# A graph network's aggregation: one transfer a step, step numbers read in eights, scalar columns weighted on VectorE

### What does this kernel compute?

```python
ex = jnp.exp(a - amax[dst])
den = jax.ops.segment_sum(ex, dst, num_segments=n)
alpha = ex / (den[dst] + 1e-16)
...
hs = (m2_s @ Ws_vlin).reshape(e, H, AS_)                                        # 4 heads x 16
hv = jnp.einsum('ecx,cd->edx', m2_v, Wv_vlin).reshape(e, H, AV, 3)              # 4 heads x 8 x 3
h = jnp.concatenate([hs, hv.reshape(e, H, AV * 3)], axis=-1)
agg = jax.ops.segment_sum(alpha * h, dst, num_segments=n)
```

### Which lines change?

The destinations of all edges are laid out by the host as one table of 128 x 1,616 integers, which SyncE loads once, in the softmax stage; the step's transfer of indices is gone. SyncE, ScalarE and VectorE read eight step numbers at a time into registers, at every eighth step; GpSimd and TensorE read none. For VectorE the block numbers stand two places later in their table, so that both readings fall on the same step. The multiply of the 64 scalar columns moves from GpSimd to VectorE; ScalarE writes the `ex` that it needs into one of two places in PSUM (`shares`), with one activation more. `weighted` becomes two semaphores.

```diff
+LOADS = -(-STEPS // 8) * 8
+LATER = 2
...
+                sp.dma_start(g["dst_of"][:, :], io["dst_of"]).then_inc(g["dst_in"], 16)
...
+def eight(nc, kind, table, at, most):
+
+    _, values = nc.values_load_multi_w_load_instructions(table[0:1, bass.ds(at.n, 8)], engines=[kind], min_val=0, max_val=most)
+    return values
...
+        shares = [banks[5 + u][:, 0:4 * H].rearrange("p (k h) -> p k h", k=4) for u in range(2)]
...
                 def body(t):
-
-                    step_loads(sp, t, g["step_s"], ((weighted, t.n - 7), (hot_done, t.n - 7)),
-                               ((idx[t.slot8][:, :], io["eidx"], loaded[t.slot8]),
-                                (val[t.slot8][:, :, :].rearrange("p k c -> p (k c)"), g["h_dram"], loaded[t.slot8])))
+                    if t.slot8 == 0:
+                        s[:] = eight(nc, ENG.SP, g["step_s"], t, SUPER - 1)
+                    wait(sp, scalars_done, t.n - 7)
+                    wait(sp, vectors_done, t.n - 7)
+                    sp.dma_start(val[t.slot8][:, :, :].rearrange("p k c -> p (k c)"),
+                                 g["h_dram"][bass.ds(s[t.slot8], 1)].rearrange("a p c -> (a p) c")).then_inc(loaded[t.slot8], 16)
...
-                    s = pool.value_load(g["step_s"][0:1, bass.ds(t.n, 1)], min_val=0, max_val=SUPER - 1)
-                    ex = g["alpha"][:, bass.ds(4 * s, 4), :]
-                    pool.wait_ge(loaded[t.slot8], 32 * (t.eighth + 1))
+                    pool.wait_ge(loaded[t.slot8], 16 * (t.eighth + 1))
                     wait(pool, summed, t.n - 3)
-                    pool.tensor_tensor(exval[t.slot4][:, :, 0:CS].rearrange("p k (h c) -> p k h c", h=H),
-                                       val[t.slot8][:, :, 0:CS].rearrange("p k (h c) -> p k h c", h=H),
-                                       ex.unsqueeze(3).to_broadcast([P, 4, H, AS]), ALU.mult)
                     pool.wait_ge(ex_done, t.n + 1)
...
-                    s = act.value_load(g["step_s"][0:1, bass.ds(t.n, 1)], min_val=0, max_val=SUPER - 1)
-                    ex = g["alpha"][:, bass.ds(4 * s, 4), :]
-                    wait(act, weighted, t.n - 3)
+                    if t.slot8 == 0:
+                        s[:] = eight(nc, ENG.Activation, g["step_s"], t, SUPER - 1)
+                    ex = g["alpha"][:, bass.ds(4 * s[t.slot8], 4), :]
+                    wait(act, vectors_done, t.n - 3)
+                    wait(act, scalars_done, t.n - 1)
                     wait(act, summed, t.n - 3)
+                    act.activation(shares[t.slot], ex, ACT.Copy)
...
                 def body(m):
+                    if m.slot8 == 0:
+                        if m.inside(STEPS):
+                            s[:] = eight(nc, ENG.DVE, g["step_s"], m, SUPER - 1)
+                        b[:] = eight(nc, ENG.DVE, g["step_b"], m, BLOCKS - 1)
                     t = m
                     if t.inside(STEPS):
-                        dve.wait_ge(loaded[t.slot8], 32 * (t.eighth + 1))
                         wait(dve, summed, t.n - 3)
                         dve.scalar_tensor_tensor(hot[t.slot4][:, :, :], iota.unsqueeze(1).to_broadcast([P, 4, P]),
                                                  g["block128"][:, bass.ds(t.n, 1)],
-                                                 idx[t.slot8][:, 4:8].unsqueeze(2).to_broadcast([P, 4, P]),
+                                                 dst_of[:, bass.ds(4 * s[t.slot8], 4)].unsqueeze(2).to_broadcast([P, 4, P]),
                                                  ALU.add, ALU.is_equal).then_inc(hot_done, 1)
-                    t = m + -2
+                        dve.wait_ge(loaded[t.slot8], 16 * (t.eighth + 1))
+                        dve.wait_ge(ex_done, t.n + 1)
+                        dve.tensor_tensor(exval[t.slot4][:, :, 0:CS].rearrange("p k (h c) -> p k h c", h=H),
+                                          val[t.slot8][:, :, 0:CS].rearrange("p k (h c) -> p k h c", h=H),
+                                          shares[t.slot].unsqueeze(3).to_broadcast([P, 4, H, AS]), ALU.mult).then_inc(scalars_done, 1)
+                    t = m + -LATER
                     if t.inside(STEPS):
-                        b = dve.value_load(g["step_b"][0:1, bass.ds(t.n, 1)], min_val=0, max_val=BLOCKS - 1)
-                        there = agg[:, bass.ds(b, 1), :].rearrange("p a c -> p (a c)")
+                        there = agg[:, bass.ds(b[m.slot8], 1), :].rearrange("p a c -> p (a c)")
                         dve.wait_ge(summed, t.n + 1)
                         wait(dve, added, t.n)
                         dve.tensor_tensor(there, there, banks[t.slot4][:, 0:W], ALU.add).then_inc(added, 1)
...
                     pe.wait_ge(hot_done, t.n + 1)
-                    pe.wait_ge(weighted, t.n + 1)
+                    pe.wait_ge(scalars_done, t.n + 1)
+                    pe.wait_ge(vectors_done, t.n + 1)
```

More of the change, by code:

```diff
@@ L110, in gnn @@
         block128 = top.enter_context(nc.sbuf_tensor("block128", [P, STEPS], F32))
-        step_s = top.enter_context(nc.sbuf_tensor("step_s", [P, STEPS], I32))
-        step_b = top.enter_context(nc.sbuf_tensor("step_b", [P, STEPS], I32))
+        step_s = top.enter_context(nc.sbuf_tensor("step_s", [P, LOADS], I32))
+        step_b = top.enter_context(nc.sbuf_tensor("step_b", [P, LOADS + 8], I32))
         yy = top.enter_context(nc.sbuf_tensor("yy", [P, 4 * SUPER], F32))
@@ L129, in gnn @@
                 attention_edges(nc, g)
+                g["dst_of"] = upper.enter_context(nc.sbuf_tensor("dst_of", [P, 4 * SUPER], I32))
+                g["dst_in"] = upper.enter_context(nc.semaphore("dst_in"))
                 segment_softmax(nc, g)
@@ L288, in _ @@
                 dve.tensor_scalar(g["block128"][:, :], b_f[:, :], float(P), None, ALU.mult)
-                dve.tensor_copy(g["step_s"][:, :], s_f[:, :])
-                dve.tensor_scalar(g["step_b"][:, :], b_f[:, :], float(BLOCKS - 1), None, ALU.min)
+                dve.tensor_copy(g["step_s"][:, 0:STEPS], s_f[:, :])
+                dve.memset(g["step_s"][:, STEPS:LOADS], 0)
+                dve.tensor_scalar(g["step_b"][:, LATER:LATER + STEPS], b_f[:, :], float(BLOCKS - 1), None, ALU.min)
+                dve.memset(g["step_b"][:, 0:LATER], 0)
+                dve.memset(g["step_b"][:, LATER + STEPS:LOADS + 8], 0)
                 for c, (a, z) in enumerate(EARLY0):
@@ L890, in step_loads @@
         sp.dma_start(out, src[bass.ds(s, 1)].rearrange("a p c -> (a p) c")).then_inc(sem, 16)
+def eight(nc, kind, table, at, most):
+    _, values = nc.values_load_multi_w_load_instructions(table[0:1, bass.ds(at.n, 8)], engines=[kind], min_val=0, max_val=most)
+    return values
 def attention_aggregate(nc, g):
-    w, banks, io, agg = g["w"], g["banks"], g["io"], g["agg"]
+    w, banks, io, agg, dst_of = g["w"], g["banks"], g["io"], g["agg"], g["dst_of"]
     W = C + H
+    ENG = mybir.EngineType
     with ExitStack() as ctx:
@@ L903, in sem @@
             return ctx.enter_context(nc.semaphore(f"ag_{name}"))
-        idx = [sb(f"idx{u}", [P, 8], I32) for u in range(8)]
         val = [sb(f"val{u}", [P, 4, C]) for u in range(8)]
@@ L909, in attention_aggregate @@
         loaded = [sem(f"loaded{u}") for u in range(8)]
-        zeroed, hot_done, weighted, ex_done, summed, added = (sem(x) for x in (
-            "zeroed", "hot_done", "weighted", "ex_done", "summed", "added"))
+        zeroed, hot_done, scalars_done, vectors_done, ex_done, summed, added = (sem(x) for x in (
+            "zeroed", "hot_done", "scalars_done", "vectors_done", "ex_done", "summed", "added"))
         iota = banks[4][:, 0:P]
+        shares = [banks[5 + u][:, 0:4 * H].rearrange("p (k h) -> p k h", k=4) for u in range(2)]
         with nc.Block() as block:
@@ L916, in _ @@
             def _(sp):
+                s = []
                 def body(t):
-                    step_loads(sp, t, g["step_s"], ((weighted, t.n - 7), (hot_done, t.n - 7)),
-                               ((idx[t.slot8][:, :], io["eidx"], loaded[t.slot8]),
-                                (val[t.slot8][:, :, :].rearrange("p k c -> p (k c)"), g["h_dram"], loaded[t.slot8])))
+                    if t.slot8 == 0:
[4 more added lines that the diff above has]
+                                 g["h_dram"][bass.ds(s[t.slot8], 1)].rearrange("a p c -> (a p) c")).then_inc(loaded[t.slot8], 16)
                 loop(sp, body, 0, STEPS, STEPS)
@@ L937, in body @@
                                        wide[t.slot4][:, :, :].unsqueeze(3).to_broadcast([P, 4, 3 * H, AV]), ALU.mult)\
-                        .then_inc(weighted, 1)
+                        .then_inc(vectors_done, 1)
                 loop(pool, body, 0, STEPS, STEPS)
@@ L957, in _ @@
                 dve.wait_ge(zeroed, 1)
+                dve.wait_ge(g["dst_in"], 16)
+                s, b = [], []
                 def body(m):
+                    if m.slot8 == 0:
+                        if m.inside(STEPS):
```

(9 more changed lines are left out.)

### What did one profiled run look like?

How to read it: one execution, slowest core, us unless ns; L and a number is a source line. 1 busy time by engine, 2 the same in 40 slices (tenths; PEclk the granted TensorE clock), 3 DMA queues, 4 the chain that set the end, 5 groups by cost and what they waited for, 6 DMA issues and landing times. The chain is left out here.

```text
span 8251.5 us, 202673 instructions
## 1 busy us (share of the span) xinstructions
PE 7093.6 (86%) x48227; PEld 5907.2 (72%) x48227; DVE 7556.1 (92%) x18614; ACT 5166.3 (63%) x17382; POOL 5565.4 (67%) x5953
## 2 busy tenths in 40 slices
PE   6899999999999999999999477779888888888888
PEld 4888888888888888888888366666555555555556
DVE  5999999999999999999999655554999999999999
ACT  2666666666666666666666311113777777777776
POOL 2777777777777777777776177771777777777773
PEclk5999999999999999999999799995999999999999
DMA  3443344434343344333333266651333333333332
GB/s 104 108 108 105 106 105 105 106 106 106 106 105 106 105 106 105 105 105 105 105 105 96 64 178 177 177 155 39 93 92 88 89 89 89 89 89 89 88 89 59
DMA packets 854751, 855.52 MB, mean 104 GB/s; under 512 B 478992, under 2 KB 636560, under 8 KB 854160
## 3 DMA queue, kind: packets, MB, share of 16 engines
q0 software_dynamic: 241920, 413.20, 20.6%
q1 hardware_dynamic: 612176, 437.39, 18.7%
q10 hardware_dynamic: 576, 4.01, 0.1%
HBM read 705.56 MB, written 148.44 MB: 103 GB/s over the span
## 5 line engine op out<-in xcount | busy, mean ns | idle before, releaser
L1219 POOL DMA_INDIRECT agg<-tab_conv,ce_idx x1808 | 1708.7, 945 | 867.7 <-issue 620.0
L464 POOL DMA_INDIRECT ae_gsrc<-tab_src,ae_idx x1616 | 1533.8, 949 | 748.3 <-issue 460.8
L467 POOL DMA_INDIRECT ae_gdst<-tab_dst,ae_idx x1616 | 1645.3, 1018 | 540.4 <-issue 538.9
L1308 PE MATMUL psum<-ce_prod,ce_plain 128*128 128x384 f32 x3616 | 1539.5, 507 | 328.6 <-DVE ce_prod L1281 275.6
L1293 ACT ACTIVATE ce_prod<-ce_raw,ce_y 128x64 f32<-128x64 f32 x5424 | 1464.4, 333 | 0.0
L1291 ACT ACTIVATE ce_prod<-ce_raw,ce_y 128x160 f32<-128x160 f32 x1808 | 753.1, 417 | 515.0 <-DVE ce_raw L1240 515.0
L709 ACT ACTIVATE ae_second_t<-psum 128x512 f32<-128x512 f32 x1212 | 731.7, 604 | 504.8 <-PE psum L619 499.0
L1310 PEld LDWEIGHTS psum<-ce_prod,ce_plain 128*128 128x128 f32 x3616 | 687.6, 190 | 479.4 <-issue 1.2
L1308 PEld LDWEIGHTS psum<-ce_prod,ce_plain 128*128 128x128 f32 x3616 | 546.9, 191 | 475.6 <-DVE ce_plain L1269 343.5
L627 PE MATMUL psum<-pack_sb,ae_first_t 128*128 128x200 f32 x3232 | 850.1, 345 | 2.2 <-ACT ae_first_t L705 2.0
L985 PE MATMUL psum<-ag_exval,ag_hot 128*128 128x164 f32 x3616 | 615.1, 314 | 236.6 <-issue 128.4
(11 more groups left out here) (215 smaller groups left out, 19916.9 us busy)
## 6 DMA issues: line engine op xcount, KB each, us to landing
ag_val<-h_dram SPq DMA_DIRECT2D x452, 320.0 KB, 3.2
h_dram<-ae_hout SPq DMA_DIRECT2D x404, 320.0 KB
agg<-in_query SPq DMA_DIRECT2D x452, 128.0 KB
ae_rin<-in_rin SPq DMA_DIRECT2D x404, 128.0 KB
agg<-tab_conv,ce_idx POOLq DMA_INDIRECT x1808
ae_gsrc<-tab_src,ae_idx POOLq DMA_INDIRECT x1616
ae_gdst<-tab_dst,ae_idx POOLq DMA_INDIRECT x1616
ag_idx<-in_eidx SPq DMA_DIRECT2D x452, 4.0 KB, 2.6
```

The source lines that it names most:

```text
L464: pool.indirect_dma_start(gsrc[t.slot4][:, k, :], None, g["tab_src"], bass.IndirectOffsetOnAxis(ap=idx[t.slot4][:, k:k + 1], axis=0))\
L467: pool.indirect_dma_start(gdst[t.slot4][:, k, :], None, g["tab_dst"], bass.IndirectOffsetOnAxis(ap=idx[t.slot4][:, 4 + k:5 + k], axis=0))\
L1219: pool.indirect_dma_start(node[t.slot8][:, k, :], None, g["tab_conv"], bass.IndirectOffsetOnAxis(ap=idx[t.slot8][:, k:k + 1], axis=0))\
L1308: pe.matmul(b_a[t.slot], plain[t.slot4][:, k, :], prod[t.slot][:, k, 96:480], start=(k == 0), stop=False, skip_group_check=True)
```

### How fast was the old version?

| | before |
|---|---|
| time, median of 3 executions (lowest to highest) | 8252.48 us (8251.33 to 8253.95) |
| profiled execution: its time, its span | 8253.35 us, 8251.5 us |
| PE, DVE, ACT, POOL busy over the span | 86%, 92%, 63%, 67% |
| mean granted TensorE clock, share of full speed | 0.968 |
| first weighting of the aggregation on POOL | 4700.9 us |
| PE, DVE, ACT, POOL busy from 5000 to 5100 us, within it | 72.5, 57.3, 18.6, 76.1 us |
| DMA share and rate in the same 100 us | 0.63, 177 GB/s |

### Faster or slower?

The kernel now needs 1.6% more time.

| | before | after |
|---|---|---|
| time, median of 8 executions (lowest to highest) | 8253.4 us (8251.33 to 8257.71) | 8381.86 us (8380.99 to 8382.79) |
| ratio to before, 95% interval | | 1.0155 (1.0144 to 1.0166) |
| profiled execution: its time, its span | 8253.35 us, 8251.5 us | 8378.07 us, 8375.9 us |
| mean granted TensorE clock | 0.968 | 0.946 |
| first instruction of POOL behind the aggregation | 5545.4 us | 5673.0 us |

The kernel became 1.55% slower, by 128 us. The aggregation begins at the same time as before (POOL's first weighting at 4699.5 us against 4700.9) and ends 127.6 us later, so the whole loss lies in this stage.

What follows compares the result with a forecast made beforehand. TensorE was to bound the aggregation at 1.51 us a step, matmuls 1.38 plus a handover, against 1.87 before. 452 x (1.87 - 1.51) = 163 us, less a few for filling, gave 8095 us, range 8050 to 8190.

Steps and rivals of the forecast that it cites:

- the price of a reading of eight numbers on VectorE: In the aggregation, VectorE's reading of eight numbers costs 0.97 us, twice in eight steps, raising VectorE to 1.40 us a step.
- the next limit: In the aggregation, TensorE's matmuls, 1.38 us a step, set the pace after the change; 1.51 us with a handover.
- SyncE set the step before: In the aggregation, SyncE's queue set the 1.87 us step; the change cuts SyncE to roughly 0.7 us, off the path.
- VectorE's dense cost: In the aggregation, VectorE's one-hot 0.65 us, new multiply about 0.31 and addition 0.20 need 1.16 us a step without readings.
- a handover: In the aggregation, passing work between steps, added to TensorE's 1.38 us of matmuls for an expected step of 1.51 us.
- The gain that was forecast: Over 452 aggregation steps, 1.87 falls to 1.51 us: 163 us less a few for filling, kernel about 8095 us.
- The rival that the prediction named: On VectorE in the aggregation, sixteen numbers each cost 0.97 us: 3.10 us a step, 560 us more, 8810 us; slower: 0.08.

### Why was the prediction wrong?

**The step that failed is the price of a reading of eight numbers on VectorE.** The prediction priced it at 0.97 us, the gap that a reading of one number left in SyncE's queue, and gave VectorE two of them in eight steps, 1.94 us. With that VectorE came to 1.40 us a step and stayed below TensorE, which was to be the next limit at 1.51 us. The two readings measured 5.69 us of pause. The load of eight numbers is cheap (0.60 us, against 0.30 us for one on VectorE), but each number brings its own bounds check on the queue of the engine that reads it, about 0.28 us, and VectorE has sixteen in a row. In the pause VectorE has no work behind which that could hide, and after 1.4 us TensorE has none either. So a round of eight steps took 17.06 us, 2.13 us a step: 9.89 us of VectorE's own work (as measured with the checks left out), 5.69 us of pause, and 1.48 us in which VectorE is held up by TensorE.

**The main cause of the slower kernel is these bounds checks on VectorE's queue.** With the checks of VectorE's sixteen numbers left out and all else as in the changed kernel, it took 8033.5 us, 2.7% less than before (ratio 0.9729), instead of 1.55% more. A round of eight steps went from 17.06 to 10.93 us: the pause from 5.69 to 1.04 us, and what lies outside the pause from 11.37 to 9.89 us. Over 56.5 rounds these are 4.65 x 56.5 = 263 us and 1.48 x 56.5 = 84 us. The loads are not it: with VectorE's readings done once ahead of the loop, so without the loads too, the kernel took 8002.81 us, only 31 us less.

**The second part, about 84 us, goes by the traces to TensorE's clock, which the prediction had not counted.** In the pause of the changed kernel the granted clock falls from 1.00 to 0.50, that is from 2.4 to 1.2 GHz, and it stays low for about the first 5 us of matmuls; 64 matmuls then take 11.51 us against 9.83 us at full clock. The Trainium skill, "TensorE: Matmul & The Clock Gate", Part 1, has these two levels, with the lower one after idleness; the stretches of this trace agree (0.50 behind the pause, 1.00 later in the round). VectorE's waits for TensorE lie in the stretch at 0.50 alone, and without the checks, at 1.00, there are none; no run keeps the pause and the full clock, so this part is read from the traces and not tested by itself.

**What was right.** SyncE set the step before, and the change took it off the path: no engine waits for a transfer any more. VectorE's dense cost was forecast as 1.16 us a step and measures 1.22.

**What else was off, and did not decide the outcome.** TensorE was overpriced: 1.38 us a step plus a handover, 1.51 in all, was the length of a step that stood alone. With work waiting and at full clock its eight matmuls took 1.11 us, so with the checks left out the next limit is VectorE and not TensorE: eight steps of 1.22 us and a pause of 1.04 us make a round of 10.93 us, 1.37 us a step. The gain that was forecast, 158 us, is then surpassed by 66 us. So even for the kernel without the checks the forecast has the wrong engine as the limit. The multiply that moved to VectorE does not explain the loss: with it moved back to GpSimd and the checks kept the kernel took 8384.35 us, the same, because TensorE sets the pace outside the pause. With the checks left out it would sit on the engine that sets the pace, and what it costs there was not run.

**The rival that the prediction named had the place right and the size wrong.** It said that the kernel would end slower because each of the sixteen numbers would cost its own 0.97 us on VectorE, with nothing to hide them, 560 us more. Each cost 5.69 / 16 = 0.36 us, load included, and the loss was 128 us. The prediction gave a slower kernel 0.08. The kernel's trace before had the means to price it: there, VectorE's one reading a step shows as a load of 0.30 us, a FUSED_REGOPS of 0.190 and a SEQ_ASSERT of 0.023 us, in the queue's own rows of that line. The prediction took SyncE's gap as paid once for eight numbers, as if they would share it.

**Reading in eights is not what lost.** With VectorE reading one number at a time, two a step, the kernel took 8314.75 us, still slower than before. Before, VectorE read and checked one number a step, most of it behind its running one-hot (0.15 to 0.28 us showed), in a step that the transfers set anyway. Now it reads and checks two a step and no transfer sets the step. Packing them into one pause made it 67 us worse.

### What carries over to other kernels?

Price a reading into registers by the rows of the engine's own queue, and split it into what is paid once (the load) and what is paid for each number (here the bounds check): only the first is spread by reading in groups. If a table is made so that its numbers cannot leave their bounds, leaving out the run-time check can be worth more than grouping: here it gained 348 us, while grouping the checked readings lost 67. A pause in one engine's queue is charged twice when TensorE also loses its clock in it, and as long as the pause and the slow matmuls behind it set the round, taking work off that engine may change nothing, as moving the multiply did here.

### What did the runs show of the hardware that was not expected?

- A load of eight numbers into registers took 0.60 us on DVE and 0.52 to 0.55 us on SyncE and ScalarE, a load of one 0.30 us on DVE and 0.27 us on SyncE. The Trainium skill, "DMA: Bandwidth & Descriptors", Latency and other measured facts, gives `tensor_load` a floor of about 600 ns; the loads of one number here lie at half of it, and the measurement decides.
- The same check takes 0.183 + 0.023 us on DVE's queue and 0.147 + 0.018 us on those of SyncE and ScalarE, on DVE 1.25 times as long. The Trainium skill, "Advanced Engine Details and Errata", Clock Domains, has DVE's sequencer at 0.96 GHz and those of the others at 1.2 GHz, a ratio of 1.25; this trace agrees.
- A pause of 5.5 us in TensorE once in 17 us held its mean granted clock in the stage at 0.80 to 0.81; a pause of 1.10 us once in 11 us left it at 1.00.
